# Three pairs of PSUM banks in rotation for two matmul stages of a fused Perceiver layer, with loads re-ordered and the last step split

**Trace summary.** The page is one execution under the profiler, slowest core; times in us unless marked ns, Lnnn a source line. Parts: engine busy times, 40 slices in busy tenths (PEclk is TensorE's granted clock), DMA queues, the critical chain, the costliest instruction groups (busy, mean ns, idle before and its releaser), DMA issues.

```text
span 252.9 us, 8778 instructions
## 1 busy us (share of the span) xinstructions
PE 244.5 (97%) x3762; PEld 219.0 (87%) x3762; DVE 174.9 (69%) x439; ACT 91.1 (36%) x211; POOL 73.5 (29%) x131
## 2 busy tenths in 40 slices
PE   8999998999999999999999999999999999999994
PEld 7999997899889988999889989999989987887662
DVE  1245774765497746978489747977588848858885
ACT  2236440563035512463036513462056403432310
POOL 3100053560118201470118201560138011821441
PEclk9999999999999999999999999999999999999999
DMA  6958984964040124105040224005000000000001
GB/s 178 391 192 277 337 265 142 403 260 172 3 166 4 45 124 153 42 3 169 3 169 21 80 91 169 23 1 169 3 3 22 5 0 3 25 3 0 23 0 41
DMA packets 9941, 26.42 MB, mean 104 GB/s; under 512 B 1168, under 2 KB 6576, under 8 KB 7856
## 3 DMA queue, kind: packets, MB, share of 16 engines
q1 hardware_dynamic: 9904, 25.87, 29.1%
HBM read 24.82 MB, written 1.05 MB: 102 GB/s over the span
## 4 chain that ended last, share of the span: by engine, by line
PE 87%; DVE 6%; DMA 2%; issue 2%; POOL 1%; SPq 1%; ACT 1%; POOLq 0%; DVEq 0%
PE ps_x L527 11%; PE ps_s L440 7%; PE pair1a L513 6%; PE pair1a L412 6%; PE pair1b L513 6%; PE pair0b L382 5%; PE pair0a L412 5%; PE pair0a L382 4%; PE pair1a L487 4%; PE pair0a L487 3%; PE pair0b L487 3%; DMA wq<-in_wq 2%; PE ps_z L358 2%; PE ps_y L645 2%; PE pair1b L487 2%
## 5 line engine op out<-in xcount | busy, mean ns | idle before, releaser
L527 PE MATMUL ps_x<-wo,att 128*128 128x256 f32 x128 | 29.2, 381 | 0.0
L527 PEld LDWEIGHTS ps_x<-wo,att 128*128 128x128 f32 x128 | 23.7, 190 | 3.3 <-issue 0.4
L1429 POOL TENSOR_TENSOR b_var<-b_mv,ln_eps 128x1 f32<-128x1 f32 x7 | 1.3, 192 | 74.7 <-DVE b_mv L1076 74.7
L808 ACT ACTIVATE lin_t<-pair1a 128x256 f32<-128x256 f32 x8 | 3.1, 385 | 46.3 <-PE pair1a L358 46.3
L440 PE MATMUL ps_s<-qt,keys_t 128*32 128x64 f32 x1024 | 18.4, 228 | 0.9 <-issue 0.9
L1072 DVE TENSOR_TENSOR x<-ps_x,x_bo 128x256 f32<-128x256 f32 x8 | 3.4, 425 | 22.0 <-PE ps_x L527 22.0
L412 PE MATMUL pair1a<-q_sb,wk 64*128 64x128 f32 x128 | 18.3, 283 | 0.3
L412 PE MATMUL pair1b<-q_sb,wk 64*128 64x128 f32 x128 | 18.5, 285 | 0.0
L440 PEld LDWEIGHTS ps_s<-qt,keys_t 128*32 128x32 f32 x1024 | 17.5, 151 | 1.1 <-issue 1.1
L487 PE MATMUL pair0b<-prob_t,keys 64*128 64x128 f32 x128 | 18.4, 284 | 0.0
L487 PE MATMUL pair1a<-prob_t,keys 64*128 64x128 f32 x128 | 17.5, 277 | 0.5 <-DVE x L1273 0.4
(11 more groups left out here) (239 smaller groups left out, 703.8 us busy)
## 6 DMA issues: line engine op xcount, KB each, us to landing
keys_t<-in_ctx_t SPq DMA_DIRECT2D x8, 1028.0 KB, 6.2
keys<-in_ctx_k SPq DMA_DIRECT2D x8, 1024.0 KB
wq<-in_wq SPq DMA_DIRECT2D x2, 512.0 KB, 5.4
wk<-in_wk_t SPq DMA_DIRECT2D x2, 512.0 KB, 7.4
wv<-in_wv SPq DMA_DIRECT2D x1, 1024.0 KB, 5.1
wo<-in_wo SPq DMA_DIRECT2D x1, 1024.0 KB, 7.3
out<-x SPq DMA_DIRECT2D x8, 128.0 KB, 1.7
sw_raw<-in_swqkv_t SPq DMA_DIRECT2D x1, 768.0 KB, 5.9
```

The lines of the kernel that those rows point to most:

```text
L527: last = mm(ps_x[:, 0:D], att[:, c, :], wo[:, c, :], start=(c == 0), stop=(c == HP - 1))
L808: return nc.scalar.activation(o, i, ACT.Copy)
L1429: g.tensor_tensor(mean, src, eps[:, 0:n], ALU.add).then_inc(s[mean_s], 1)
```

**Old kernel.**

| what | value |
|---|---|
| time, three runs | median 255.24 us (255.21 to 257.14) |
| profiled execution | 254.72 us, its span 252.9 us |
| TensorE busy | 244.5 us, 97% of the span, in 3762 matmuls |
| VectorE, ScalarE, GpSimd busy | 174.9, 91.1, 73.5 us |
| TensorE's share of the chain that ended last | 87% |
| stretch 123.5 to 151.5 us (one middle step) | TensorE busy 27.98 of 28.00 us |
| stretch 207.4 to 231.2 us (last step) | TensorE busy 23.24 of 23.80 us, fillers included |
| stretch 231.2 to 252.9 us (tail) | TensorE busy 16.68 of 21.70 us, granted clock 0.98 |
| `y_mean` on GpSimd in the tail | 244.58 us, 0.19 us long; `y_rinv` starts at 244.85 |
| `f_top` on VectorE in the tail | starts at 247.61; `dq` starts at 247.80 |

**Computes.**

```python
x = x + xattn(layernorm(x), ctx)      # 16 heads of 64; key j is seen by query i only where j % 32 == i
x = x + linattn(layernorm(x))         # qkv, RMS norm of q and k, rope, relu features, num / (den + eps),
                                      # out projection, RMS norm with gain
x = x + ternary_ffn(layernorm(x))     # activations rounded to 8 bits, weights -1, 0, 1, scale and bias
# xattn: softmax(q k^T * scale) v, k = ctx @ Wk, v = ctx @ Wv, then @ Wout + bout
```

**Change tried.**

`qt_job` and `mix_job` go round three pairs of banks: the two old pairs and (`ps_z`, `ps_x`). Jobs wait for the drain of the job that last used their pair; job 2 of q and the store of keys-and-values wait for the other users of `ps_z` and `ps_x`. In the loads, rows 1 and 2 of x come after both halves of Wq, Wv is asked for when tile 0's last q job is drained, and the tables of the output and ternary stages follow the second tile's keys in step 1. In the last step the scores are taken in two halves, the spreading of the probabilities is done in two parts with `back_x3` ahead of it, and `back_norm` and `back_xn` come later. Fillers go from 39 to 36 and 7 to 5 at the start, and from 8, 7, 7 to 4, 5, 2 in the last step. In the tail two small operations on scalars are folded into others.

```diff
         pairs = [(ps("pair0a"), ps("pair0b")), (ps("pair1a"), ps("pair1b"))]
         ps_s, ps_x, ps_y, ps_z = ps("ps_s"), ps("ps_x"), ps("ps_y"), ps("ps_z")
         num_bank = pairs[1][0]
+        slots = (pairs[1], pairs[0], (ps_z, ps_x))
+
+        def qt_banks(j):
+
+            return slots[j % 3]
+
+        def mix_banks(j):
+            return slots[(JOBS + j) % 3]
...
             for j in range(2):
                 cols = slice(j * INNER // 2, (j + 1) * INNER // 2)
                 sp.dma_start(wq[:, :, cols], wq_v[:, :, cols]).then_inc(s[f"wq{j}_in"], 16)
-                if j == 0:
-                    load_x(slice(1, 3), "x12_in")
+            load_x(slice(1, 3), "x12_in")
             for j in range(2):
...
-            sp.wait_ge(s["sc_filled"], 1)
+            sp.wait_ge(s["qt_by_act"], JOBS)
             sp.dma_start(wv[:, :, :], a["wv"].rearrange("(k p) n -> p k n", p=P)).then_inc(s["wv_in"], 16)
             sp.dma_start(wo[:, :, :], a["wo"].rearrange("(c p) n -> p c n", p=P)).then_inc(s["wo_in"], 16)
...
-            broadcast(gout[:, :], "sgout", D, "self_in")
             sp.dma_start(rope_tab[:, :], a["rope"]).then_inc(s["self_in"], 16)
             broadcast(sbias[:, :], "sbqkv", 3 * D, "self_in")
-            sp.dma_start(swo[:, :, :], a["swo_t"].rearrange("(k p) n -> p k n", p=P)).then_inc(s["self_in"], 16)
-            broadcast(sbo[:, :], "sbo", D, "self_in")
-            broadcast(fbias[:, :], "fbias", D, "ffn_in")
-            broadcast(wscale[:, :], "wscale", 1, "ffn_in")
-            sp.dma_start(packed[:, :, :], a["packed_t"].rearrange("(k p) n -> p k n", p=P)).then_inc(s["ffn_in"], 16)
...
             for t in range(TILES):
                 if t == 0:
                     sp.wait_ge(s["sc_filled"], 2)
                     load_keys(1)
+                    sp.dma_start(packed[:, :, :], a["packed_t"].rearrange("(k p) n -> p k n", p=P)).then_inc(s["ffn_in"], 16)
+                    broadcast(wscale[:, :], "wscale", 1, "ffn_in")
+                    broadcast(fbias[:, :], "fbias", D, "ffn_in")
+                    sp.dma_start(swo[:, :, :], a["swo_t"].rearrange("(k p) n -> p k n", p=P)).then_inc(s["out_in"], 16)
+                    broadcast(gout[:, :], "sgout", D, "out_in")
+                    broadcast(sbo[:, 0:D], "sbo", D, "out_in")
                 if t + 2 < TILES:
                     sp.wait_ge(s["sc_filled"], t + 1)
+                    sp.wait_ge(s["q_filled"], 2 * (t + 1) + 1)
                     load_keys_t(t + 2)
...
             def qt_job(t, j):
...
-                pair = pairs[(j + 1) % 2]
+                pair = qt_banks(j)
...
                 elif j == 1:
                     pe.wait_ge(s["q_set"], 2 * t + 2)
+                elif j == 2:
+                    pe.wait_ge(s["xn_t_set"], min(t + 2, TILES))
+                    if t == 0:
+                        pe.wait_ge(s["wk1_in"], 16)
+                    if t >= 2:
+                        pe.wait_ge(s["b_xn_lo_set"], t - 1)
+                        pe.wait_ge(s["qk_set"], t - 1)
                 else:
-                    wait_qt(pe, t, j - 1)
-                    if t == 0 and j == 2:
-                        pe.wait_ge(s["wk1_in"], 16)
+                    wait_qt(pe, t, j - 2)
...
                 for c in range(CH):
                     b, half = c // 2, c % 2
+                    bank = ps_x if t == TILES - 1 and c >= CH // 2 else ps_s
+                    if t == TILES - 1 and c == CH // 2:
+                        last.then_inc(s["sc_half_filled"], 1)
+                        pe.wait_ge(s["x1_set"], t)
...
-                            last = mm(ps_s[g * 32:(g + 1) * 32, c * H * QG:(c + 1) * H * QG],
+                            last = mm(bank[g * 32:(g + 1) * 32, c * H * QG:(c + 1) * H * QG],
...
             def transpose_scores(t):
+                if t == TILES - 1:
+                    pe.wait_ge(s["sc_keys_half_set"], 1)
                 pe.wait_ge(s["sc_keys_set"], t + 1)
...
             def mix_job(t, j):
...
-                pair = pairs[(j + 1) % 2]
+                pair = mix_banks(j)
                 if j == 0:
                     pe.wait_ge(s[f"keys{t % 2}_in"], 32 * (t // 2 + 1))
-                    pe.wait_ge(s["prob_t_set"], t + 1)
+                    if t + 1 < TILES:
+                        pe.wait_ge(s["prob_t_set"], t + 1)
+                    else:
+                        pe.wait_ge(s["prob_half_set"], 1)
                     pe.wait_ge(s["prob9_t_set"], t + 1)
                     if t + 1 < TILES:
+                        wait_qt(pe, t + 1, 2)
+                    else:
+                        pe.wait_ge(s["mix_by_act"], JOBS * t)
+                        pe.wait_ge(s["mix_by_dve"], JOBS * t)
+                elif j == 1:
+                    pe.wait_ge(s["prob_t_set"], t + 1)
+                    if t + 1 < TILES:
                         wait_qt(pe, t + 1, 3)
+                    else:
+                        pe.wait_ge(s["b_xn_lo_set"], t)
+                        pe.wait_ge(s["qk_set"], t)
+                elif j == 2:
+                    if t + 1 < TILES:
+                        wait_qt(pe, t + 1, JOBS)
                     else:
                         pe.wait_ge(s["lin_t_set"], t - 1)
                         pe.wait_ge(s["f_t_set"], t - 2)
                         pe.wait_ge(s["x3_set"], t - 2)
-                elif j == 1:
-                    if t + 1 < TILES:
-                        wait_qt(pe, t + 1, JOBS)
-                    else:
-                        pe.wait_ge(s["mix_by_act"], JOBS * t)
-                        pe.wait_ge(s["mix_by_dve"], JOBS * t)
                 else:
-                    pe.wait_ge(s["mix_by_act"], JOBS * t + j - 1)
-                    pe.wait_ge(s["mix_by_dve"], JOBS * t + j - 1)
...
             def back_qk(u):
                 pe.wait_ge(s["b_xn_lo_set"], u + 1)
                 pe.wait_ge(s["x1_set"], u + 1)
+                if u == TILES - 2:
+                    pe.wait_ge(s["sc_keys_set"], TILES)
...
+                    pe.wait_ge(s["mix_by_act"], JOBS * (u + 1) + 2)
+                    pe.wait_ge(s["mix_by_dve"], JOBS * (u + 1) + 2)
...
-                mm(y_bank(u), ones[:, :], sbo[0:1, :], start=True, stop=False)
+                pe.wait_ge(s["pads_set"], 5)
+                mm(ps_y[:, 0:D + 1], ones[:, :], sbo[0:1, :], start=True, stop=False)
...
                 scores(t)
                 back_lin(w)
-                back_xn(u)
                 pe.wait_ge(s["mix_by_act"], JOBS * t)
                 pe.wait_ge(s["mix_by_dve"], JOBS * t)
-                keep_clock(8, pairs[0][0])
+                keep_clock(4, pairs[0][0])
                 transpose_scores(t)
+                back_xn(u)
                 back_quant(z)
                 back_out(w)
                 back_qk(u)
                 back_ffn(z)
-                keep_clock(7, pairs[0][0])
+                keep_clock(5, pairs[0][0])
                 transpose_prob(t)
                 back_v(u)
-                keep_clock(7, pairs[0][0])
+                keep_clock(2, pairs[0][0])
                 for j in range(JOBS):
                     mix_job(t, j)
...
-            keep_clock(39, ps_x, 128)
+            keep_clock(36, ps_x, 128)
             pe.wait_ge(s["ident_in"], 16)
             transpose_xn(0)
-            keep_clock(7, ps_x)
+            keep_clock(5, ps_x)
...
-                if u >= 0:
+                if u >= 0 and front:
                     back_xn(u)
                 drain_scores(t)
+                if not front:
+                    back_xn(u)
...
+            def last_scores(t, i):
+
+                bank, done = ((ps_s, "sc_half_filled"), (ps_x, "sc_filled"))[i]
+                n, half = (t + 1 if i else 1), ("" if i else "_half")
+                part = slice(i * CH * H // 2, (i + 1) * CH * H // 2)
+                dve.wait_ge(s[done], n)
+                V.tensor_tensor(masked[:, part, :],
+                                bank[:, i * CH * H * QG // 2:(i + 1) * CH * H * QG // 2].rearrange("p (n q) -> p n q", q=QG),
+                                eye4.unsqueeze(1).to_broadcast([P, CH * H // 2, QG]), ALU.mult)\
+                    .then_inc(s[f"masked{half}_set"], 1)
+                dve.wait_ge(s[f"masked{half}_set"], n)
+                V.tensor_reduce(sc_keys[:, part], masked[:, part, :], X, ALU.add).then_inc(s[f"sc_keys{half}_set"], 1)
...
+            def last_spread(t):
+
+                dve.wait_ge(s["prob_t_filled"], t + 1)
+                for part in range(2):
+                    chunks, cols = slice(part * TB, (part + 1) * TB), slice(part * TB * H, (part + 1) * TB * H)
+                    V.tensor_tensor(prob_t[:, chunks, :, :].rearrange("p c h q -> p (c h) q"),
+                                    ps_s[:, cols].unsqueeze(2).to_broadcast([P, TB * H, GQ]),
+                                    eye8.unsqueeze(1).to_broadcast([P, TB * H, GQ]), ALU.mult)\
+                        .then_inc(s["prob_t_set" if part else "prob_half_set"], 1)
```

(101 more changed lines are left out.)

**Forecast.** TensorE was taken to bound the kernel, busy 244.5 of 252.9 us, so only its waits could be won. The terms 3 + 0.8 + 0.45 - 0.5 gave about 3.7 us less: 251.6 us, between 249.9 and 253.6.

**Effect.** New time over old: 0.975, so faster.

The kernel after took 249.50 us (248.83 to 250.03) against 255.66 us (255.13 to 257.14) for the kernel before, measured beside it: ratio 0.975, 95% interval 0.972 to 0.979. The forecast was 251.6 us with a range of 249.9 to 253.6, so the direction held and the gain was undersized: 6.2 us instead of about 3.7.

A forecast was written before the change was run, and what follows sets the result against it.

The forecast's parts named there:

- the wait of the q jobs: In the q jobs, a third bank pair ends waits for drains: about 0.4 us for each of eight sets, about 3 us.
- its term for the last step: Last step: with the ternary result ahead and half the spreading before it, the first mix job starts about 0.8 us earlier.
- The loss at the start: At the start, x rows behind Wq bring the second tile's normalised rows about 0.7 us late; some 0.5 us stay.
- Fillers taken out are worth nothing by themselves: The fillers taken out only fill waits of TensorE, so removing them alone gains nothing.
- The way feared for a slower outcome: Last step: fewer fillers halve the granted clock for 13 us of matmuls, about 260 us; slower by over 1%: 0.04.
- The tail: In the tail, the small additions folded away are worth 0.27 and 0.19 us, entered in the sum as 0.45.

**Why the prediction had the right direction and too small a gain.**

**The main cause is the third pair of banks.** Put alone into the kernel before, it took 250.58 us against 255.14: 4.6 us of the gain of 6.2. With two pairs a q job started 0.14 to 0.15 us behind the end of VectorE's drain of the banks that it takes over, and its starts were 1.07 and 1.13 us apart; with three pairs they are 0.89 or 0.90 apart. The order of the loads alone left the time where it was (ratio 0.998, interval 0.995 to 1.000), the last step's changes alone as well (1.000, interval 0.997 to 1.004), and the full change with the old loads measured 0.974, like the full change itself.

**The step that failed is the size of that term.** The forecast put the wait of the q jobs at 0.4 us for each of eight sets, about 3 us in all. It took the excess of two distances, 1.07 and 1.13 us between job starts where a job without a wait takes 0.89. Each was read rightly, but the sum stopped there. By the timelines a middle step lost 0.49 us in its q jobs (4.17 to 3.68 us), because the last q job too starts slowly behind its wait (0.18 us between its first two matmuls, 0.11 between later ones) and so reaches the first mix job 0.08 us late, and another 0.10 us in its mix jobs (4.21 to 4.11 us), which go round the same banks and which the forecast left out. With the third pair alone the two stages, q jobs and mix jobs, took 7.78 or 7.79 us in every middle step, before 8.37 to 8.45. That is 0.59 to 0.67 us in each of six steps, 3.7 us. Tile 0's q jobs gave 0.40 us as forecast (4.17 to 3.77), step 0's jobs 0.42 (9.53 to 9.11), and the last step 0.41 (14.73 to 14.32 from its scores to the stage behind the mix jobs). Of this last, 0.34 us is no wait in the rotation: the first mix job got a pair other than the one that holds the ternary product, and no longer waits until VectorE has read it (10.48 to 10.14 us behind the scores). The forecast had that wait in its term for the last step; that the third pair removes it by itself was overlooked. In sum 4.9 us, near the 4.6 us of the time.

**The loss at the start was smaller than forecast, and how large it is stays open.** The forecast subtracted 0.5 us, since the rows of x that come after Wq reach the second tile late. The wait came: TensorE stood 0.69 us for the normalised rows, and in the two profiles of before and after the first q-by-Wk matmul went from 11.11 to 11.43 us, 0.32 us later. The scores behind it still came 0.08 us earlier, for the third pair saved 0.40 us in between. But in the old order TensorE can wait for the second half of Wq instead: 0.20 us in the one trace that the forecast rested on, 1.01 and 1.25 us with the third pair alone and with the last step alone, while the full change with the old loads shows no such wait. So that matmul started at 10.73 to 11.93 us in four traces with the old order (mean 11.33) and at 11.43 to 11.55 in three with the new one (mean 11.50): the loss of 0.2 us between the means lies within the scatter of the old order, and the times show none clear of their noise (the loads alone: 255.14 against 255.14 us).

**The last step came out near the forecast, with one point wrong.** It was put at 0.8 us for the start of the first mix job, which came 1.00 us earlier (10.48 to 9.48 us behind the scores), of which the third pair alone gives 0.34. Beside the third pair the step's changes brought the keys-and-values stage 0.64 us nearer to the scores (14.32 to 13.68 us). "Fillers taken out are worth nothing by themselves" was wrong: with the old 8, 7 and 7 fillers put back into the kernel after, the first mix job started 0.55 us later. In the kernel before the fillers ended before the job's data were there; once the chain on VectorE was shorter, TensorE reached the last seven only 0.25 us before the data were ready and took 0.94 us for them. The way feared for a slower outcome, a lower clock, did not come: the granted clock stayed 1.00 in the last step with either number.

**The tail gave 0.14 us, not 0.45.** Two small operations went, an addition on GpSimd (`y_mean`) and one step on VectorE (`f_top`), but others took their place on the path. `f_floor`, which replaces `f_var` ahead of the root, took 0.35 us on GpSimd where the addition took 0.19, so the 0.19 us saved on VectorE came to 0.03 (1.58 to 1.55 us from the start of the last aggregation to that of the reciprocal). `y_rinv` did end 0.27 us earlier behind the squares, but the last residual also needs `y_g`. VectorE starts that 0.75 us behind the squares, hardly sooner than before (0.76), and now ends it at 239.82 us, after `y_rinv` (239.77); before, `y_g` was done 0.20 us ahead of `y_rinv`. So the 0.27 us came to 0.12 (1.40 to 1.28 us from the start of the squares to that of the residual).

```profile
239.22 0.55 POOL L1570 TENSOR_TENSOR y_rinv<-y_sq,minus_half 128x1 f32<-128x1 f32 x1 [0.20 <-ACT y_junk L941]
239.41 0.41 DVE L1255 TENSOR_TENSOR y_g<-ps_y,gout 128x256 f32<-128x256 f32 x1
...
239.94 0.48 DVE L1260 SCALAR_TENSOR_TENSOR x<-y_g,y_rinv,x 128x256 f32<-128x256 f32 x1
...
241.19 0.35 POOL L1579 TENSOR_SCALAR f_floor<-f_mv 128x1 f32<-128x1 f32 x1 [1.43 <-DVE f_mv L1268]
```

**What the terms sum to.** 4.9 for the banks, 0.6 for the last step beside them and 0.1 for the tail make 5.6 us, near the 5.5 us between the two spans. That is partly luck: in the profiled pair the start and the unexplained stops also changed (a stop of 0.9 us in step 1 went, step 0 took 0.27 us more). The medians differ by 6.2; the profiled execution of before, 254.72 us, was quicker than its median of 255.66, so a forecast built on its trace may have seen too little of the waits at the start. Between the third pair alone (250.58 us) and the full change with the old loads (248.79 us) lie 1.8 us, of which the last step and the tail account for 0.8 in the traces; the fewer fillers at the start (36 and 5 in place of 39 and 7) were never tried alone. What the rest is, a stop, a load, these fillers or chance, stays open: the medians of before themselves were 255.14 to 255.66 us from one set of runs to the next.

**What to carry to other kernels.**

On an engine that the profile calls 97% busy, compare the starts of equal jobs with the pitch inside a job: whatever exceeds the pitch is a wait, and it has to be summed over every stage that goes round the same buffers, down to the first instruction of the next stage. A third buffer pays when producing a job takes less than half the time in which a buffer is filled, handed over and drained (for the q jobs here 0.89 us against half of 2.07). The mix jobs, at 1.03 us each on average against half of 2.04, were near that balance with two pairs already, and the four of a step gained only 0.10 us. Fillers are free only as long as the wait that they fill lasts: when the chain behind that wait is shortened, take them out in the same change.

**What the runs showed of the hardware.**

The stop marked "issue" in the first 45 us moves with the loads. In the traces with the old load order that had one in step 1's scores, near 40 us, it took 0.91, 0.41 and 1.18 us; in the three with the new order it stood in step 0's value stage, near 32 us, with 0.24, 1.21 and 0.52 us. With the third pair alone there was none in either place; it had two stops in the q projections of later steps, 0.36 us near 97 us and 0.66 us near 180 us, where three other traces had 0.15 to 0.26 us near 99 or 179. So the order of the loads is not all of it. Each falls in the middle of a run of equal matmuls with no wait in the program. The fetching of instructions is a candidate, and the page of the kernel after shows a queue for them:

```profile
q8 instruction: 30, 0.49, 0.8%
```

0.49 MB in 30 packets is 16 KB each. The Trainium skill, page "Runtime: NRT & Kernel Launch", section "Instruction fetch mechanics", says that an engine's instructions are refilled in blocks of 16 KiB over a DMA queue of their own, and that this is mostly hidden; the size of the packets agrees. That the stop is such a refill behind the loads was not tried and is not shown.

GpSimd took 0.35 us for a two-operation `tensor_scalar` on one column of 128 partitions, and 0.19 us for a `tensor_tensor` addition of the same size: moving a step of VectorE into GpSimd's addition cost 0.16 us there of the 0.19 us that it saved on VectorE.
